# Graph layer on one core: a new order of VectorE's step, and two more routed turns with fewer scattered groups

### Which function is being tuned?

```python
def layer(x, row, col, norm, edge_attr, W, b):
    msg_x = norm[:, None] * h[col]                 # h = relu(layernorm(x)), 6250 x 128
    agg = segment_sum(msg_x, row, num_segments=6250)
    agg_e = segment_sum(norm[:, None] * edge_attr, row, num_segments=6250)   # 32 wide
    return concatenate([agg, agg_e], axis=1) @ W + b

out = x + layer(h, src, dst, edge_weight, edge_attr_32, W, b)
```

### What was edited?

The number of routed turns goes from 32 to 34, which takes 5,120 edges from the scattered groups: there are 156 of them where there were 162. Group g is placed in step g * 172 // 156, so the groups are spread over the first 172 of the 175 steps (35 turns of five, the last one only finishing), and some steps have no group. VectorE's order within a step is new. The other engines keep their order within a step. The loop of the further passes is written out instead of looped; it isn't entered as long as one pass is enough. The reduction that finds the first and last node of each turn works on 68 partitions of 1,280 indices, where it had 128 of 640.

```diff
-TURNS = 32
+TURNS = 34
...
+    HALF_NG = -(-NG // 2)
+    NG2 = 2 * HALF_NG
+    PARTS = 2 * TURNS
+    GROUP_STEPS = TURNS * STEPS + 2
...
-        def scatters(n, s):
-            return not isinstance(n, int) or n * STEPS + s < NG
+        group_of_step = {g * GROUP_STEPS // NG: g for g in range(NG)}
+
+        def group_at(n, s):
+            return group_of_step.get(n * STEPS + s)
...
 # VectorE
-            def turn(n, half, par):
+            def turn(n, par):
...
                 for s in range(STEPS):
-                    j, t, k = PER * s, n * STEPS + s, RC * s
-                    if s and scatters(n, s - 1):
-                        make_index(n, s - 1)
-                    elif s == 0 and two:
-                        make_index(n - 1, STEPS - 1)
+                    j, k, before_g, after_g = PER * s, RC * s, group_at(n, s - 1), group_at(n, s + 1)
+                    if s and two:
+                        add_O(n, j - 2)
+                    elif before:
+                        add_O(n - 1, NB - 2)
+                    if before_g is not None:
+                        make_index(before_g)
                     if routes:
                         make_OH(n, par, k + 1)
                     if two:
...
                         add_O(n, j - 1)
                     elif before:
                         add_O(n - 1, NB - 1)
+                    if two:
+                        make_LW(n, par, j + 1)
                     if routes:
                         make_OH(n, par, k + 2)
+                    if after_g is not None:
+                        make_X(after_g)
+                    if two:
+                        make_LW(n, par, j + 2)
+                    if routes:
+                        make_OH(n, par, k + 3)
                     if prep and s == 0:
-                        places(n + 1, 1 - par, half + par + 1)
+                        places(n + 1, 1 - par)
                         make_H(n + 1)
                     if prep and s == 1:
                         pieces_rest(n + 1, 1 - par)
                     if prep and s == 3:
                         pieces_3(n + 1, 1 - par)
+                    if after_g is not None:
+                        make_S(after_g)
                     if two:
-                        make_LW(n, par, j + 1)
-                    if scatters(n, s + 1):
-                        make_X(t + 1, n + (s == STEPS - 1), (s + 1) % STEPS, (par + s + 1) % 2)
-                    if routes:
-                        make_OH(n, par, k + 3)
+                        add_O(n, j)
                     if prep and s in (1, 2, 3):
                         pick(n + 1, s - 1)
-                    if two:
-                        add_O(n, j)
-                        make_LW(n, par, j + 2)
-                    if scatters(n, s + 1):
-                        make_S(t + 1, (s + 1) % STEPS, (par + s + 1) % 2)
                     if prep and s == STEPS - 1:
                         make_pos(n + 1, 1 - par)
-                    if two:
-                        add_O(n, j + 1)
                     if routes and s < STEPS - 1:
                         make_OH(n, par, k + RC)
                     elif prep:
                         make_OH(n + 1, 1 - par, 0)
...
             def drain():
+                add_O(TURNS, NB - 2)
                 add_O(TURNS, NB - 1)
```

More of the change, by code:

```diff
@@ L61, in gnn_kernel @@
     COUNTS = [(0, 2), (2, 2), (4, 1)]
-    BASES = TURNS + NG
+    BASES = TURNS + NG2
     ZCOL = NP * F // P // 8
     RAMP = -(-N // WIN_S)
-    assert F == P and D == 32 and FULL_P == P - 1 and 0 <= PAD < GROUP and 4 * TURNS == P and NG % 2 == 0 and TURNS * STEPS < NG <= TURNS * STEPS + STEPS
+    assert F == P and D == 32 and FULL_P == P - 1 and 0 <= PAD < GROUP and PARTS <= P and STEPS < NG <= GROUP_STEPS
     tables = [nc.dram_tensor(f"table{r}", (NP, F), F32).ap() for r in range(TABLES)]
@@ L296, in gnn_kernel, with one_pass @@
                   *((s, NB * (TURNS + 1)) for s in (LW_set, Mr_ready, Mr_set, O_ready, O_added))]
-        def scatters(n, s):
-            return not isinstance(n, int) or n * STEPS + s < NG
+        group_of_step = {g * GROUP_STEPS // NG: g for g in range(NG)}
+        def group_at(n, s):
+            return group_of_step.get(n * STEPS + s)
         def after(eng, s, value):
-            if not isinstance(value, int) or value > 0:
+            if value > 0:
                 eng.wait_ge(s, value)
-        def one_pass(eng, head, turn, drain, written_out):
+        def one_pass(eng, head, turn, drain):
             head()
[L309 to L320, removed]
+            for n in range(TURNS + 1):
+                turn(n, n % 2)
             drain()
@@ L374, in clear_table, with load_group @@
                 sp.dma_start(flat, zeros[:].unsqueeze(1).to_broadcast([P, 8, ZCOL])).then_inc(table_set[r], 16)
-            def load_group(s, group):
-                last = isinstance(group, int) and group == NG - 1
+            def load_group(group):
+                s = group % STEPS
+                last = group == NG - 1
                 e0 = E - GROUP if last else group * GROUP + E0
@@ L419, in _ @@
             sp.wait_ge(by_chunk_out, 16)
-            def turn(n, half, par):
-                fixed = isinstance(n, int)
-                if fixed and n == TURNS:
-                    return
+            def turn(n, par):
                 for s in range(STEPS):
-                    if s == 0 and not (fixed and n > TURNS - 3):
+                    if s == 0 and n < TURNS - 2:
                         sp.wait_ge(pay_set, n + 1)
-                        sp.sem_inc(slot_taken, 1)
                         load_redges(par, n + 2)
-                    if s == 1:
-                        if not (fixed and n < 2):
+                    if s == 1 and n < TURNS:
+                        if n >= 2:
                             sp.wait_ge(O_ready, n * NB)
-                            sp.sem_inc(slot_taken, 1)
                         load_rwindow(par, n)
[L435 to L439, removed]
+                    g = group_at(n, s)
+                    if g is not None and g + STEPS < NG:
+                        sp.wait_ge(index_set, g + 1)
+                        load_group(g + STEPS)
+                        load_window(g + STEPS)
             def one(main):
@@ L446, in head @@
                     for s in range(STEPS):
-                        load_group(s, s)
-                        load_window(s, s)
-                one_pass(sp, head, turn, lambda: None, main)
+                        load_group(s)
+                        load_window(s)
+                one_pass(sp, head, turn, lambda: None)
             all_passes(sp, one)
@@ L471, in _ @@
                 act.dma_start(to[0:most], of[E0:E0 + most * 2 * GROUP].rearrange("(p r c) -> p r c", r=2, c=GROUP)).then_inc(done, 16)
-                act.dma_start(to[most:HALF_NG, 0, :], of[None, E0 + most * 2 * GROUP:E0 + (NG - 1) * GROUP]).then_inc(done, 16)
-                act.dma_start(to[most:HALF_NG, 1, :], of[None, E - GROUP:E]).then_inc(done, 16)
+                for r in range(2):
+                    e0 = min(E0 + (most * 2 + r) * GROUP, E - GROUP)
+                    act.dma_start(to[most:HALF_NG, r, :], of[None, e0:e0 + GROUP]).then_inc(done, 16)
             act.dma_start(w_last[None, PAD:GROUP], edge_weight[None, E - GROUP + PAD:E]).then_inc(w_out, 16)
@@ L502, in _, with scale, copy_Ms @@
             copy_hT(QUADS - 1)
-            def scale(g, es, xs):
+            def scale(g):
+                xs = g % 2
                 act.wait_ge(X_set, g + 1)
                 for k in range(CH):
-                    last = act.activation(X_s[:, xs, k, 0:WIN_S], X_s[:, xs, k, 0:WIN_S], ACT.Copy, scale=w_s[:, es, k:k + 1])
+                    last = act.activation(X_s[:, xs, k, 0:WIN_S], X_s[:, xs, k, 0:WIN_S], ACT.Copy, scale=w_s[:, g % STEPS, k:k + 1])
                 last.then_inc(XW_set, 1)
-            def copy_Ms(n, s, i):
-                k, B = BATCHES[i][1], n * (2 * STEPS) + 2 * s + i
+            def copy_Ms(g, i):
+                k, B = BATCHES[i][1], 2 * g + i
                 act.wait_ge(Ms_ready, B + 1)
@@ L514, in copy_Ms, with copy_rows @@
                 act.copy(M_s[0:KS, i, 0:k, :], Ms_ps[0:KS, 0:k * P].rearrange("p (k c) -> p k c", c=P)).then_inc(Ms_set, 1)
-            def copy_rows(n, s, i):
-                (k0, k), B = BATCHES[i], n * (2 * STEPS) + 2 * s + i
+            def copy_rows(g, i):
+                (k0, k), B = BATCHES[i], 2 * g + i
                 act.wait_ge(Y_ready, B + 1)
                 if i == 0:
-                    after(act, sent, n * STEPS + s - 3)
-                act.copy(rows[:, s, k0:k0 + k, :], Ys_ps[:, 0:k * C1].rearrange("p (k c) -> p k c", c=C1)).then_inc(rows_set, 1)
+                    after(act, sent, g - 3)
+                act.copy(rows[:, g % STEPS, k0:k0 + k, :], Ys_ps[:, 0:k * C1].rearrange("p (k c) -> p k c", c=C1)).then_inc(rows_set, 1)
             def pieces_1(m, par):
```

(154 more changed lines are left out.)

54 lines of the change are left out of this document (26 added, 28 removed).

### Where does the old version spend its time?

How to read it: one execution, slowest core, us unless ns; L and a number is a source line. 1 busy time by engine, 2 the same in 40 slices (tenths; PEclk the granted TensorE clock), 3 DMA queues, 4 the chain that set the end, 5 groups by cost and what they waited for, 6 DMA issues and landing times.

```text
span 2084.0 us, 44336 instructions
## 1 busy us (share of the span) xinstructions
PE 1737.4 (83%) x14437; PEld 1543.3 (74%) x14437; DVE 1766.5 (85%) x4539; ACT 1089.2 (52%) x2581; POOL 1655.2 (79%) x997
## 2 busy tenths in 40 slices
PE   2588888888888888888889888888888888888871
PEld 1477777777777777777778777777787777777761
DVE  5588898888988988888888888988988889888755
ACT  2365555555555555555555555555555555555520
POOL 4188888888888888888888888888888888888881
PEclk8799999999999999999999999999999999999975
DMA  8655555555555555555555555555555555555437
GB/s 230 212 100 86 82 89 80 83 92 84 92 83 82 91 78 89 87 82 87 87 82 77 91 83 83 91 86 82 91 78 85 91 84 93 83 76 83 57 36 255
DMA packets 302227, 196.94 MB, mean 95 GB/s; under 512 B 111012, under 2 KB 268981, under 8 KB 301480
## 3 DMA queue, kind: packets, MB, share of 16 engines
q0 software_dynamic: 139968, 63.11, 32.5%
q1 hardware_dynamic: 160396, 126.30, 22.3%
q10 hardware_dynamic: 1626, 4.59, 0.7%
HBM read 114.20 MB, written 80.31 MB: 93 GB/s over the span
## 4 chain that ended last, share of the span: by engine, by line
PE 53%; DVE 19%; DMA 9%; issue 9%; POOL 5%; SPq 1%; ACT 1%; POOLq 0%; DVEq 0%; ACTq 0%
PE Mr_ps L1062 15%; PE Or_ps L1072 13%; DVE area_x L832 8%; DMA table<-area_g,index 8%; PE R_ps L1039 8%; PE Ys_ps L1014 7%; PE Ms_ps L1004 6%; POOL table L658 5%; PE TC_ps L1053 3%; DVE OH L818 2%; DVE xb_sb L840 2%; DVE area_x L823 2%; DVE rank L804 1%; DVE area_g L760 1%; DMA area_g<-table 1%
## 5 line engine op out<-in xcount | busy, mean ns | idle before, releaser
L658 POOL DMA_INDIRECT table<-area_g,index x972 | 1634.2, 1681 | 373.3 <-issue 225.0
L1062 PE MATMUL Mr_ps<-area_x 125*128 125x128 f32 x3136 | 472.4, 290 | 207.4 <-DVE area_x L832 202.8
L1062 PEld LDWEIGHTS Mr_ps<-area_x 125*128 125x128 f32 x3136 | 391.9, 193 | 304.7 <-DVE area_x L832 291.5
L840 DVE TENSOR_TENSOR xb_sb<-xb_sb,Or_ps 128x384 f32<-128x384 f32 (+1 forms) x480 | 281.8, 587 | 230.5 <-PE Or_ps L1072 226.7
L1072 PE MATMUL Or_ps<-G_r,area_x 128*128 128x128 f32 x3136 | 446.4, 281 | 16.7 <-DVE xb_sb L840 16.7
L832 DVE SCALAR_TENSOR_TENSOR area_x<-ramp,area_x 125x128 f32<-125x128 f32 x1568 | 451.9, 346 | 0.0
L1039 PE MATMUL R_ps<-OH,pay 128*101 128x512 bf16 (+1 forms) x1920 | 439.4, 337 | 3.2 <-DVE OH L818 2.4
L550 ACT COPY area_x<-Mr_ps 128x384 f32<-128x384 f32 (+1 forms) x480 | 244.6, 510 | 340.0 <-PE Mr_ps L1062 330.0
L1072 PEld LDWEIGHTS Or_ps<-G_r,area_x 128*128 128x128 f32 x3136 | 393.5, 194 | 19.2 <-issue 19.2
L818 DVE TENSOR_SCALAR OH<-wide,pos,valid 128x1226 bf16<-128x1226 f16 x640 | 390.2, 610 | 0.1
L521 ACT COPY area_g<-Ys_ps 128x387 f32<-128x387 f32 x324 | 156.5, 483 | 384.6 <-DMA table<-area_g,index 271.0
(11 more groups left out here) (114 smaller groups left out, 1009.3 us busy)
## 6 DMA issues: line engine op xcount, KB each, us to landing
src_bc<-src_by_chunk_rows SPq DMA_DIRECT2D x162, 384.0 KB
ea_s<-in_edge_attr_dram SPq DMA_DIRECT2D x162, 96.0 KB
table<-area_g,index POOLq DMA_INDIRECT x972, 3.5
ea_r<-in_edge_attr_dram SPq DMA_DIRECT2D x32, 320.0 KB
table<-zeros SPq DMA_DIRECT2D x3, 3136.0 KB, 15.7
G_s<-g_rows SPq DMA_DIRECT2D x162, 32.0 KB, 3.5
area_h<-table SPq DMA_DIRECT2D x7, 448.0 KB, 9.5
area_x<-table SPq DMA_DIRECT2D x7, 448.0 KB, 10.9
```

The costliest lines, as they stand in the source:

```text
L658: pool.indirect_dma_start(tables[r], bass.IndirectOffsetOnAxis(index[:, s, k:k + 1], 0), rows[:, s, k, 0:F], None, bounds_check=bound, oob ...
L840: dve.tensor_tensor(xb_sb[:, h0:h0 + k, :], xb_sb[:, h0:h0 + k, :], Or_ps[:, 0:k * P].rearrange("p (k c) -> p k c", c=P), ALU.add).then_in ...
L1062: last = pe.matmul(Mr_ps[:, i * P:(i + 1) * P], XT[0:SLOTS, (par + s) % 2, h0 + i - HIS[s], 0:P], LW[0:SLOTS, (par + 1 + j) % 2, i, :], st ...
```

### What were the times without the change?

| what | value |
|---|---|
| median of 3 runs | 2080.41 us (2080.15 to 2085.38) |
| the profiled execution: its own time | 2085.82 us |
| its span in the trace | 2084.0 us |
| PE busy | 1737.4 us (83%) |
| DVE (VectorE) busy | 1766.5 us (85%) |
| ACT (ScalarE) busy | 1089.2 us (52%) |
| POOL (GpSimd) busy | 1655.2 us (79%) |

### What was expected?

The prediction took GpSimd's indirect DMAs to bound the kernel: 2080 us, less 71 for 36 fewer DMAs, plus 13 lost to hand-overs, gives about 2022 us, with a range of 1988 to 2072.

### Did it help?

Slower: a run takes 2.6% more time than it did.

The changed kernel takes 2135.72 us (2135.18 to 2136.9, 4 runs) where the kernel before took 2082.41 us (4 runs): a ratio of 1.0256, 95% interval [1.0238, 1.0274]. It is slower by 53 us. The profiled execution has a span of 2135.1 us (2084.0 before).

The account below looks back on a forecast made before the run.

Parts of the forecast that it names:

- Step one: On GpSimd: its 972 indirect DMAs with gaps and transfer waits, 1921.7 of 2084.0 us, set the pace for other engines.
- Step two: On GpSimd: 36 of the 972 indirect DMAs go, at 1.98 us each, so 71 us less.
- Step three: In VectorE's step: all three one-hot sets before the first output's addition make the added work fit more easily; no size.
- Step four: On VectorE and TensorE: two turns add some 75 and 65 us, which fit into 227 and 203 us of waits.
- The strongest way to the other side: VectorE's and TensorE's waits are their own hand-over, unshortened by the order; ten steps add 75 us: about 2155 us.

### Why was the prediction wrong?

The prediction was 2022 us with a range of 1988 to 2072, from the argument that GpSimd sets the pace, that 36 DMAs fewer therefore save 71 us, and that the added work of VectorE and TensorE fits into their waits. Measured were 2135.72 us.

**The main cause.** `places`, four small operations with which VectorE begins to prepare the next turn, was moved behind the step's last one-hots. That stalls ScalarE, and TensorE behind it, once a turn. With `places` alone put back the kernel takes 2090.59 us, so 45 of the 53 us lost are this stall, and what is left is 0.45% over the kernel before. Why 36 fewer DMAs brought no gain is a second matter. The indirect DMAs on GpSimd became longer, so that 936 of them with their gaps and waits for their own transfers take 1919.1 us where 972 took 1921.7: the 71 us came to nothing. In the changed kernel this isn't what the others wait for, as its chain of work that ended last goes through VectorE (42%) and TensorE (38%). GpSimd and its transfers hold the others up once `places` is put back: leaving out half of the DMAs there takes off another 54 us (2036.2 us).

GpSimd's account shows what became of its relief. Its sum is that of its DMAs, its short gaps and its waits for its own transfers; the next column is its waits for VectorE's indices, some 67 to 70 us of which are the start of the kernel.

| kernel | DMAs | mean of one, ns | sum, us | waits for indices, us | both, us | span, us |
|---|---|---|---|---|---|---|
| before | 972 | 1681 | 1921.7 | 85.8 | 2007.5 | 2084.0 |
| changed | 936 | 1727 | 1919.1 | 129.7 | 2048.8 | 2135.1 |
| changed, `places` back | 936 | 1751 | 1940.1 | 69.0 | 2009.1 | 2085.3 |
| new order, 32 turns | 972 | 1711 | 1973.4 | 71.9 | 2045.3 | 2115.3 |
| the same, `places` back | 972 | 1733 | 1989.2 | 69.4 | 2058.6 | 2129.2 |
| old order, 34 turns | 936 | 1702 | 1870.0 | 208.7 | 2078.7 | 2186.7 |

An account like this explains the time only where GpSimd hardly waits for indices beyond the start: rows three to five. In the changed kernel and in the old order with 34 turns the waits for indices fill what others hold up.

**Step one, GpSimd sets the pace before the change: wrong.** With half of its DMAs left out the kernel before took 2067.93 us, a gain of 12 us, and TensorE still waited 210.3 us for VectorE's local one-hots and VectorE 217.8 us for TensorE's output. An engine near its limit (beyond the start it waited only some 19 us for indices) and ScalarE's 271.0 us of waits for its transfers were read as the pace. GpSimd held the others up by about 12 us; the limit for most of the way was the hand-over of VectorE and TensorE, in which each waits for a result of the other. The page before the change had pointed there: its chain goes through TensorE (53%) and VectorE (19%), and through DMAs and GpSimd for 14%. With the two turns alone, in the old order, GpSimd's sum fell by 52 us, from 1921.7 to 1870.0, and the kernel took 109 us more.

**Step two, a DMA costs 1.98 us whatever VectorE does: wrong.** At this fixed price 36 x 1.98 = 71 us would have come off GpSimd, but the mean DMA rose by 46 ns, which on 936 is 43 us, the short gaps came to 237.7 us where 936 / 972 of 225.0 would be 216.7, another 21 us, and the waits for its own transfers to 64.8 where they would be 60.2, 5 us. That leaves 2 to 3 us of the 71. Nor is the new order always the dearer one: with half of the DMAs left out one took 1948 ns in the old order and 1735 ns in the new one with `places` put back.

**Step three, the new order eases the hand-over: right, but not read to its end.** TensorE's waits for the local one-hots fell from 202.8 to 18.2 us. With 34 turns the old order took 2191.49 us and the new one with `places` put back 2090.59 us, so this part of the order is worth 101 us. The prediction followed the one-hots and the additions and left the third thing that had moved: the preparation of the next turn, whose first results ScalarE waits for at a fixed place in its own order. The stall that this makes was put at nothing. In the trace of the kernel before ScalarE waited 18.3 us for these results; after the change 135.6 us, and TensorE waited 95.7 us for the copy behind. Removing the stall gave 45 us and not the 95.7, since GpSimd's transfers then ended the waits: the chain went through them and GpSimd for 57% of the span.

**Step four, the work of two turns fits into the waits: wrong for the old order, near for the new.** The size of the work was right: with the two turns alone, in the old order, VectorE was busy for 75.7 us more and TensorE for 62.2, where the estimates were 75 and 65. But they cost 109 us, about 11 us for each of the ten added steps. The hand-over repeats in every step, and TensorE's waits for the local one-hots grew with the steps (202.8 to 248.4 us) instead of being filled. In the changed kernel VectorE's busy time grew by 100.6 us and TensorE's by 82.0: the 680 `make_OH` took 639 ns each where they took 609 in the old order with 34 turns, and TensorE's mean granted clock was 0.95 where it was 0.971. That the work itself fits is shown by the new order with 34 turns, `places` put back and half of the DMAs left out: 2036.2 us. That cut also shortens VectorE's work: `make_OH` took 598 ns there and 644 ns with all the DMAs, about 31 us on 680 of them, so the 54 us aren't GpSimd's pace alone.

**The strongest way to the other side** was given as 2155 us, if the waits were VectorE's and TensorE's own and the order didn't shorten them. The first half came true; the order did shorten them, and the time was lost elsewhere.

Taken in this order, the turns (with the groups spread) cost 109 us, the new order gave 101 of them back, and the late `places` took 45: 109 - 101 + 45 = 53 us. Taken from the other side the parts come out differently. With 32 turns the new order cost 33 us on its own, and putting `places` back made it 18 us slower still (2115.74 to 2134.07 us). In these two kernels the chain goes through the DMAs and GpSimd for 62% and 76% of the span, and with `places` back GpSimd's sum is 15.8 us longer, the mean DMA 1733 ns where it was 1711. That a stall of the other engines costs nothing there is read from this and not shown by a run of its own.

**What stays open** is why the DMAs grew. Some of the longest point to VectorE. In the new order with 32 turns and `places` put back, the timeline has (start us, us, engine, line, operation):

```profile
619.67 1.17 DVE L775 TENSOR_TENSOR H<-ramp,block_r 128x980 bf16<-128x980 f32 x1
620.17 2.95 POOL L647 DMA_INDIRECT table<-area_g,index  x1 [0.30 <-issue]
620.75 0.95 DVE L751 TENSOR_TENSOR area_g<-src_bc,src_s 128x768 f32<-128x768 f32 x1
```

The shortest DMAs take 1.55 us. This one, the longest of its kernel, took 2.95 us and ran beside `make_H` (one-hots for the next turn's preparation) and `make_S` (which sources of a group are the same). The new order puts them back to back, while in the kernel before `make_LW` follows `make_H`. In this trace the 58 DMAs that overlap `make_H` by over 0.1 us take 2252 ns on average and the others 1700; in the kernel before 58 such take 1645 ns and the others 1684. `make_H` and `make_S` both read two operands from SBUF. The Trainium skill, "GPSIMD Engine Reference", section "Key points", says that GpSimd shares its SBUF interfaces with VectorE and contends with VectorE instructions that have two SBUF inputs or run in a two-port mode. The rows agree with it as far as they go. But `make_LW` reads two operands from SBUF as well, and 76 of the 102 DMAs over 2.2 us in this trace ran beside `make_D`, most of them with `make_LW` next to it, so the number of operands alone doesn't tell the long DMAs from the short ones. No run here moved `make_S` alone: the cause is argued and not shown.

### What carries over to other kernels?

When an operation is moved within one engine's order, look up who waits for each of its results and what stands behind that wait in the other engine's order: an in-order engine passes a late small operation (here 0.2 us) on as a stall of several us to work that has nothing to do with it. An engine that is busy or waited for isn't yet the pace: cutting its work in half and leaving all else says it in one run, and a second limit may lie just beneath the first. And the price of an operation can depend on the order of a neighbouring engine (here 1681 to 1751 ns for one DMA), so a saving of "fewer operations times mean time" needs a bound for that mean.

### What did the runs show of the hardware that was not expected?

The same indirect DMA took GpSimd 1681 to 1751 ns on average in the kernels that send all DMAs, by VectorE's order and the number of turns, and 1948 ns in the old order with half of them left out. VectorE's `make_OH` moved too: the same instruction on the same shape took 610 ns in the kernel before, 639 to 662 ns in the kernels with the new order, and 598 ns in the new order with half of the DMAs left out.

An idle time of 3.2 us of TensorE was followed by six matmuls at about half speed (1.62 us where six of the same form took 0.85 us soon after), in a stretch with a granted clock of 0.83; over the whole run the mean granted clock was 0.95 with one such stall a turn and 0.969 with `places` put back. It isn't this stall alone that lowers it: in the new order with 32 turns and `places` put back it was 0.945, and there TensorE waited 155.8 us for ScalarE's copies of `Ms_ps`, which stand behind the row copies that waited for the DMAs.
